# Splitting the normalised rows before a DMA transpose instead of after a TensorE transpose, in the last pass of a graph and mixture-of-experts layer

## What was changed

The normalised row is computed twice on ScalarE: as before in f32 (`x2`), and once more, from the same `x1`, straight into f16 (the high half, in SBUF). VectorE subtracts the two for the low half, in SBUF too. One DMA transpose on SyncE's queue, two tiles ahead, turns both halves into `xT`; the four TensorE transposes and the PSUM tile `cp_x` go, and `cp_z` gets a second buffer. On VectorE the search for the best two waits for the logits instead of for the GELU, which now comes behind it, and the stage lists of VectorE, ScalarE and GpSimd are put in another order. The power that gives the roots of the first norm (eight columns) is split into two of four columns; the second half is computed three tiles later (`ratios`).

```diff
+TO_32_BYTES = 4

...
-        xT_hi = a.sb("c_xT_hi", [P, R, D], F16)
-        xT_lo = a.sb("c_xT_lo", [P, R, D], F16)
+        x16 = keep.g[:].rearrange("p a n -> p (a n)").bitcast(F16).rearrange("p (b h n) -> p b h n", b=R, h=2)
+        a.at += TO_32_BYTES
+        xT = a.sb("c_xT", [P, R, 2, D], F16)
         hT_hi = a.sb("c_hT_hi", [P, R, HC], F16)
         hT_lo = a.sb("c_hT_lo", [P, R, HC], F16)
         x2 = m.sb("c_x2", [P, X, D])
...
         conf = a.sb("c_conf", [P, G, EXPERTS])
         hconf = a.sb("c_hconf", [P, X, EXPERTS])
         ps_a = m.ps("cp_a", [P, R, D])
-        ps_x = m.ps("cp_x", [P, D])
-        ps_z = m.ps("cp_z", [P, D])
+        ps_z = m.ps("cp_z", [P, R, D])
         ps_h = m.ps("cp_h", [P, D])
         ps_c = m.ps("cp_c", [P, 2 * D], F16)
         ps_o = m.ps("cp_o", [P, R, D])

         out_done = m.sems("c_out", R)
...

+                def transpose(t):
+                    b = t.slot(R)
+                    sp.wait_ge(sem["x_lo_ok"], t.n + 1)
+                    stand_alone(sp)
+                    if t.base >= R:
+                        sp.wait_ge(sem["z_ps"], t.n + 1 - R)
+                    stand_alone(sp)
+                    sp.dma_start_transpose(xT[:, b].rearrange("p a (k n) -> p (a k) n", k=KD),
+                                           x16[:, b].rearrange("p a n -> p (a n)")).then_inc(xT_in[b], 16)
+
                 def store(t):
                     r = t.rows()
                     sp.wait_ge(sem["o_ok"], t.n + 1)
                     sp.dma_start(out[bass.ds(t.n * P, r), :], ob[0:r, t.slot(R), :]
                                  ).then_inc(out_done[t.slot(R)], 16)

-                over_tiles(sp, X, [(9, load), (-10, store)])
+                over_tiles(sp, X, [(9, load), (2, transpose), (-10, store)])
                 for q in range(R):
                     sp.wait_ge(out_done[q], 16 * len(range(q, TILES, R)))

...

-                def x2_transposes(t):
-                    pe.wait_ge(sem["x2_ok"], t.n + 1)
-                    if t.base >= 1:
-                        pe.wait_ge(sem["xT_lo_ok"], t.n)
-                    for k in range(KD):
-                        last = nc.tensor.transpose(ps_x[:, k * P:(k + 1) * P],
-                                                   x2[:, t.slot(X), k * P:(k + 1) * P], keep.ident[:])
-                    last.then_inc(sem["xT_ps"], 1)
-
                 def first_layer(t):
                     b = t.slot(R)
-                    pe.wait_ge(sem["xT_lo_ok"], t.n + 1)
-                    if t.base >= 1:
-                        pe.wait_ge(sem["best_at_ok"], t.n)
-                    nc.tensor.matmul(ps_z[:, 0:ZC], f.ones[:], f.zb16[:], start=True, stop=False)
+                    if t.base >= R:
+                        pe.wait_ge(sem["gelu_ok"], t.n + 1 - R)
+                    nc.tensor.matmul(ps_z[:, b, 0:ZC], f.ones[:], f.zb16[:], start=True, stop=False)
+                    pe.wait_ge(xT_in[b], 16 * (t.uses(R) + 1))
                     for k in range(KD):
-                        for n, (xs, ws) in enumerate(((xT_hi, f.w1_hi), (xT_lo, f.w1_hi), (xT_hi, f.w1_lo))):
-                            last = nc.tensor.matmul(ps_z[:, 0:ZC], xs[:, b, k * P:(k + 1) * P], ws[:, k, :],
+                        for n, (half_of_x, ws) in enumerate(((0, f.w1_hi), (1, f.w1_hi), (0, f.w1_lo))):
+                            last = nc.tensor.matmul(ps_z[:, b, 0:ZC], xT[:, b, half_of_x, k * P:(k + 1) * P], ws[:, k, :],
                                                     start=False, stop=(k == KD - 1 and n == 2))
                     last.then_inc(sem["z_ps"], 1)

...

-                over_tiles(pe, X, [(-5, h_transposes), (0, first_layer), (1, x2_transposes), (-5, second_layer),
-                                   (7, attention)])
+                over_tiles(pe, X, [(-5, h_transposes), (0, first_layer), (-5, second_layer), (7, attention)])

             @block.vector
             def _(dve):
...

                 def low_x2(t):
                     b = t.slot(R)
-                    dve.wait_ge(sem["xT_hi_ok"], t.n + 1)
-                    nc.vector.tensor_tensor(xT_lo[:, b, :], ps_x[:], xT_hi[:, b, :], ALU.subtract
-                                            ).then_inc(sem["xT_lo_ok"], 1)
+                    dve.wait_ge(sem["x2_ok"], t.n + 1)
+                    dve.wait_ge(sem["x_hi_ok"], t.n + 1)
+                    nc.vector.tensor_tensor(x16[:, b, 1, :], x2[:, t.slot(X), :], x16[:, b, 0, :], ALU.subtract
+                                            ).then_inc(sem["x_lo_ok"], 1)

                 def best_two(t):
                     q = t.slot(X)
-                    dve.wait_ge(sem["gelu_ok"], t.n + 1)
+                    dve.wait_ge(sem["z_ps"], t.n + 1)
                     stand_alone(dve)
-                    nc.vector.max(best[:, q, :], ps_z[:, HC:ZC]).then_inc(sem["best_ok"], 1)
+                    nc.vector.max(best[:, q, :], ps_z[:, t.slot(R), HC:ZC]).then_inc(sem["best_ok"], 1)

                 def best_places(t):
                     q = t.slot(X)
                     dve.wait_ge(sem["best_ok"], t.n + 1)
                     stand_alone(dve)
-                    nc.vector.max_index(best_at[:, q, :], best[:, q, :], ps_z[:, HC:ZC]
+                    nc.vector.max_index(best_at[:, q, :], best[:, q, :], ps_z[:, t.slot(R), HC:ZC]
                                         ).then_inc(sem["best_at_ok"], 1)

                 def pick(t):
...
                     nc.vector.scalar_tensor_tensor(ob[:, b, :], x2[:, q, :], rs2[:, q:q + 1], x1[:, q, :],
                                                    ALU.mult, ALU.add).then_inc(sem["o_ok"], 1)

-                over_tiles(dve, X, [(-10, gain), (-5, low_h), (-10, finish), (6, add_attention), (0, best_two),
-                                    (1, low_x2), (0, best_places), (-5, add_experts),
-                                    (0, pick)])
+                over_tiles(dve, X, [(-10, gain), (-5, low_h), (-10, finish), (0, best_two), (0, best_places), (0, pick),
+                                    (6, add_attention), (-5, add_experts), (2, low_x2)])

             @block.scalar
             def _(act):
...

                 def high_x2(t):
-                    b = t.slot(R)
-                    act.wait_ge(sem["xT_ps"], t.n + 1)
+                    b, q, g = t.slot(R), t.slot(X), t.slot(X) // G
                     if t.base >= R:
-                        act.wait_ge(sem["z_ps"], t.n + 1 - R)
-                    nc.scalar.activation(xT_hi[:, b, :], ps_x[:], ACT.Copy).then_inc(sem["xT_hi_ok"], 1)
+                        act.wait_ge(xT_in[b], 16 * t.uses(R))
+                    nc.scalar.activation(x16[:, b, 0, :], x1[:, q, :], ACT.Identity, bias=shift1[:, q:q + 1],
+                                         scale=rs1[:, g, 0, q % G:q % G + 1]).then_inc(sem["x_hi_ok"], 1)

                 def gelu(t):
-                    act.wait_ge(sem["z_ps"], t.n + 1)
+                    act.wait_ge(sem["best_at_ok"], t.n + 1)
                     if t.base >= H:
                         act.wait_ge(sem["hT_ps"], t.n + 1 - H)
-                    nc.scalar.activation(hb[:, t.slot(H), :], ps_z[:, 0:HC], ACT.Gelu_apprx_tanh,
+                    nc.scalar.activation(hb[:, t.slot(H), :], ps_z[:, t.slot(R), 0:HC], ACT.Gelu_apprx_tanh,
                                          scale=f.z_unscale[:]).then_inc(sem["gelu_ok"], 1)

                 def tanh(t):
...
                     nc.scalar.activation(hT_hi[:, b, :], ps_h[:, 0:HC], ACT.Copy).then_inc(sem["hT_hi_ok"], 1)

-                over_tiles(act, X, [(-5, high_h), (-6, square2), (0, gelu), (1, high_x2), (6, square1), (0, tanh),
-                                    (2, norm1)])
+                over_tiles(act, X, [(-5, high_h), (-6, square2), (2, norm1), (2, high_x2), (0, tanh), (6, square1),
+                                    (0, gelu)])

             @block.gpsimd
             def _(pool):
...
                     nc.gpsimd.tensor_scalar(base1[:, 0, :], of_group(ssq1, t), (1 + EPS) * small / D ** 3,
                                             EPS * EPS * small, ALU.mult, ALU.add).then_inc(sem["base1_ok"], 1)
-                    nc.gpsimd.tensor_scalar(base1[:, 1, :], of_group(ssq1, t), 1.0 / D ** 3, EPS,
-                                            ALU.mult, ALU.add).then_inc(sem["base1_ok"], 1)
                     nc.gpsimd.tensor_scalar(down1[:], of_group(sum1, t), -1.0 / D, None, ALU.mult
                                             ).then_inc(sem["base1_ok"], 1)
-                    pool.wait_ge(sem["base1_ok"], g * 3 + 3)
-                    nc.gpsimd.tensor_tensor(rs1[:, at], base1[:], f.powers[:], ALU.pow).then_inc(sem["rs1_ok"], 1)
+                    pool.wait_ge(sem["base1_ok"], g * 2 + 2)
+                    nc.gpsimd.tensor_tensor(rs1[:, at, 0, :], base1[:, 0, :], f.powers[:, 0, :], ALU.pow
+                                            ).then_inc(sem["rs1_ok"], 1)
                     pool.wait_ge(sem["rs1_ok"], g + 1)
```

(27 more changed lines are left out.)

## The computation

```python
xn = _layernorm(x)
x = x + gnn(xn, edges) + linear_attention(xn)
# feed-forward part, on y = _layernorm(x)
xn = layer_norm(y, ln_g, ln_b)
logits = einsum('bsd,de->bse', xn, Wg)              # 8 experts
probs = softmax(logits)
top_p, top_i = top_k(probs, 2)
conf = top_p / top_p.sum(-1, keepdims=True)
h = gelu(einsum('bsd,edh->bseh', xn, W1) + b1)      # 8 x 32 hidden
o = einsum('bseh,ehd->bsed', h, W2) + b2
combined = einsum('bskd,bsk->bsd', take_along_axis(o, top_i[..., None], axis=2), conf)
x = x + layer_norm(y + combined, out_g, out_b)
```

## Where the time went without the edit

| 800 to 900 us of the trace | PE | DVE | ACT | POOL | DMA |
|---|---|---|---|---|---|
| busy, % | 100.0 | 88.8 | 75.4 | 83.8 | 33 |

### Its profile

How to read it: one execution, slowest core, us unless ns; L and a number is a source line. 1 busy time by engine, 2 the same in 40 slices (tenths; PEclk the granted TensorE clock), 3 DMA queues, 4 the chain that set the end, 5 groups by cost and what they waited for, 6 DMA issues and landing times. The chain is left out here.

```text
span 1074.7 us, 22120 instructions
## 1 busy us (share of the span) xinstructions
PE 992.1 (92%) x5589; PEld 539.1 (50%) x5589; DVE 804.5 (75%) x2130; ACT 722.6 (67%) x1603; POOL 583.0 (54%) x1062
## 2 busy tenths in 40 slices
PE   4899999999999999959999957999999999999983
PEld 3344444444444444424444433666666666666641
DVE  5677777777777777755565664578888889889886
ACT  4877777777777777635555424677777777777752
POOL 4444344333433343324444512678888888888892
PEclk9899999999999999989999979999999999999997
DMA  4598889888888888748888933223333333323112
GB/s 154 145 253 244 243 244 241 245 243 244 242 240 244 241 244 244 209 169 221 234 227 234 233 112 120 59 80 116 102 110 107 109 109 98 117 98 110 61 62 87
DMA packets 180740, 185.29 MB, mean 172 GB/s; under 512 B 101093, under 2 KB 103870, under 8 KB 180408
## 3 DMA queue, kind: packets, MB, share of 16 engines
q1 hardware_dynamic: 175092, 173.83, 54.3%
q0 software_dynamic: 5120, 10.50, 4.6%
q10 hardware_dynamic: 452, 0.10, 0.0%
HBM read 75.05 MB, written 88.51 MB: 152 GB/s over the span
## 5 line engine op out<-in xcount | busy, mean ns | idle before, releaser
L804 PE MATMUL ap_h<-w_hi,a_xT 128*128 128x512 f16 x632 | 191.3, 385 | 11.5 <-DVE w_lo L589 7.8
L818 PE MATMUL ap_qk<-w_hi,a_xT 128*128 128x512 f16 x632 | 188.1, 379 | 0.0
L386 POOL TENSOR_TENSOR a_q<-a_q,a_total 128x256 f32<-128x256 f32 x79 | 54.6, 691 | 133.9 <-DVE a_total L508 133.8
L804 PE MATMUL ap_h<-w_lo,a_xT 128*128 128x512 f16 x316 | 121.4, 384 | 0.0
L1731 PE MATMUL cp_o<-k_logits 128*128 128x512 f16 x474 | 117.7, 385 | 3.8 <-DVE k_logits L1784 3.8
L818 PE MATMUL ap_qk<-w_lo,a_xT 128*128 128x512 f16 x316 | 119.9, 379 | 0.0
L1697 PE MATMUL cp_z<-k_logits 128*128 128x264 f16 x948 | 119.6, 276 | 0.0
L1676 PE MATMUL cp_a<-k_logits,qT_hi 128*128 128x512 f16 x316 | 107.4, 384 | 3.7 <-PEq L1029 3.7
L1973 POOL TENSOR_TENSOR k_logits<-k_logits 128x512 f32<-128x512 f32 x79 | 108.3, 1371 | 1.6 <-ACT c_x L1820 1.5
L804 PEld LDWEIGHTS ap_h<-w_hi,a_xT 128*128 128x128 f16 x632 | 62.0, 99 | 87.7 <-DMA a_xT<-a_x 12.4
L1697 PEld LDWEIGHTS cp_z<-k_logits 128*128 128x128 f16 x948 | 92.6, 98 | 13.6
(11 more groups left out here) (306 smaller groups left out, 2528.9 us busy)
## 6 DMA issues: line engine op xcount, KB each, us to landing
a_x<-in_x SPq DMA_DIRECT2D x78, 256.0 KB, 3.0
x_table<-a_x SPq DMA_DIRECT2D x78, 256.0 KB, 2.1
y_table<-a_x SPq DMA_DIRECT2D x78, 256.0 KB, 2.0
c_y<-y_table SPq DMA_DIRECT2D x78, 256.0 KB, 2.7
out_x<-k_logits SPq DMA_DIRECT2D x78, 256.0 KB, 2.0
c_y<-x_table SPq DMA_DIRECT2D x40, 256.0 KB, 4.4
h_table<-a_h SPq DMA_DIRECT2D x39, 256.0 KB, 2.0
h_table<-g SPq DMA_DIRECT2D x39, 256.0 KB, 2.0
```

The source lines that it names most:

```text
L386: nc.gpsimd.tensor_tensor(heads(qb[:, q, :]), heads(qb[:, q, :]), total[:, t.slot(R), :].unsqueeze(2).to_broadcast([P, HEADS, SLICE]), ALU ...
L804: last = nc.tensor.matmul(ps_h[:, b, :], xT[:, b, half, k * P:(k + 1) * P], ws[:, k, D:2 * D], start=(k == 0 and n == 0), stop=(k == KD - ...
L818: last = nc.tensor.matmul(ps_qk[:, b, :], xT[:, b, half, k * P:(k + 1) * P], ws[:, k, 0:D], start=(k == 0 and n == 0), stop=(k == KD - 1 a ...
```

## Measured

Run time went up by 0.95%.

The changed kernel takes 1084.8 us, median of ten runs (1080.05 to 1089.75), against 1073.88 us for the kernel before on the same chips: a ratio of 1.0095, 95% interval 1.0077 to 1.0114. It is slower by about 10 us; 1058 us had been forecast. The profiled execution took 1084.66 us, its span is 1082.7 us.

The account below looks back on a forecast made before the run. TensorE bounded the last pass at 4.92 us per step; afterwards a VectorE-ScalarE ring was to hold 4.65 us. Saving 0.27 us over 75 tiles, 20 us, less about 3 us for pipeline filling, gave 1058 us, between 1042 and 1082.

Parts of the forecast that it names:

- the 20 us that had been forecast: Last pass: a step of 4.65 us, 0.27 us less over 75 tiles, was to save 20 us.
- TensorE would allow about 4.48 us per step: Last pass: without the four transposes of x2, TensorE alone would allow 4.48 us steps instead of 4.92, saving 33 us.
- GpSimd needs 4.22 us per tile: GpSimd's busy time per step in the last pass rises from 4.12 to 4.22 us.
- 0.5 us for such handovers: Estimated time for handovers and the pick, on top of 4.10 us of VectorE and ScalarE operations in each step.
- the forecast step of 4.65: Steady step of the last pass expected at 4.65 us, 0.27 us less than before.
- The low half costs as much reading SBUF as PSUM: VectorE's low half takes 0.69 us reading PSUM and, by estimate, as much reading SBUF.
- A ring of VectorE and ScalarE, turning once per step: Seven operations from low to high half of h, 4.10 us plus some 0.5 us, put the step at 4.65 us.
- The split of the roots as a cost: On GpSimd, two powers of 1.04 us replace one of 1.67 us per four tiles.
- The transpose's latency as the way to a slower result: Path through the transpose needs 7.7 of 9.3 us; 3 us queue delay gives about 1110 us; slower by over 0.3%: 0.17.
- a step of 5.3 us by the transpose: If loads and stores in the same queue delay the transpose by 3 us, the step becomes 5.3 us.
- 3 us had been forecast: While the pipeline fills, the transpose, landing 3.4 us after issue, takes back about 3 us of the gain.

## Afterwards

### Why the prediction was wrong

**The main cause.** The change moved one operand of VectorE's low half, 512 columns per tile, from PSUM to SBUF, and this stretches GpSimd, whose list of stages now sets the step. GpSimd's addition of 512 columns takes 1.27 us undisturbed and 1.73 beside the low half, its power of four columns 1.04 or 1.42. Its list took 19.8 us per four tiles, 4.95 us per tile, as much as TensorE's list before, and in 300 us it waited only 3.8 us for other engines, apart from the round trip for the tanh, which belongs to its own list. So the 20 us that had been forecast were not won. With that one operand taken from PSUM the changed kernel took 1069.1 us instead of 1084.8, and its ratio to the kernel before 0.9951 instead of 1.0147 with the low half in the same place but both operands in SBUF. And in the old kernel the same operand alone, moved from PSUM to SBUF, cost 13.9 us (1085.6 against 1071.7), more than the whole change. What put the changed kernel 10 us above the old one, and not level with it, lies in part in the steady step (5.00 against 4.94 us) and for the rest where the last pass fills and ends, 2.6 and 3.2 us more in the profiled executions: while it fills, TensorE waited 6.50 us for the first transpose. The longer end was not taken apart by a run.

A pair of operations in the trace of the changed kernel shows the order as well: when the addition started, the low half had 0.60 us left, and the addition lost 0.46; `gain`, VectorE's next operation, which started behind the addition, took 1.76 us instead of 0.74 and ended 0.56 us after it. With one operand in PSUM the low half cost the addition nothing: it took 1.27 us each time.

The Trainium skill, "SBUF — State Buffer", section "SBUF: two separate sides", names a port pair that VectorE and GpSimd share: a VectorE operation with two SBUF inputs takes it against a GpSimd operation that reads SBUF, whichever starts first keeps it for its whole instruction, and the other is blocked. The traces agree on which operations meet and on who waits (0.46 us lost where both operands lie in SBUF, none where one lies in PSUM). They differ a little in size: the addition lost 0.46 us of the 0.60 that the low half had left, not all of it.

**TensorE would allow about 4.48 us per step: right, as far as the runs reach.** The four transposes left its list, and with GpSimd's addition cut to 32 of its 512 columns TensorE was back on the chain that ended last, the step fell to 4.55 us, and the kernel took 1051.0 us. The gain was there, and GpSimd stood before it.

**GpSimd needs 4.22 us per tile: this step failed.** The forecast took GpSimd's busy time per step before, 4.12 us, and added 0.1 us for the split of one power, which gives the roots of the first norm, into two. It left all other operations of GpSimd as long as they were. Busy time in the changed kernel is 90% of a step of 5.00 us, 4.5 us, because the same operations last longer; the two powers of the first norm took 1.39 and 1.37 us, not 1.04. And a list is longer than its busy time: GpSimd's handovers from one operation to the next that reads its result, and the round trip for the tanh, leave it idle for the other tenth with nothing else to do. The forecast had allowed 0.5 us for such handovers on VectorE and ScalarE, and none on GpSimd. It is the stretching that broke the forecast: in the kernel before, the 300 us without the 24.4 us that GpSimd waited there for VectorE and ScalarE, the tanh apart, are 4.5 us per tile with all handovers, and the 0.1 us for the split would still have fitted into the forecast step of 4.65. The step came out at 5.00 us, 0.35 longer than forecast; over the 75 steady tiles of the forecast that is 26 us, about the whole of the 27 us by which 1058 was missed.

**The low half costs as much reading SBUF as PSUM: nearly right for VectorE, and beside the point.** It took 0.73 us against 0.69 in the changed kernel, and 0.80 in the old kernel with that operand alone moved. The price was paid on GpSimd; `gain` took no longer on average than before (0.99 against 1.00 us).

**A ring of VectorE and ScalarE, turning once per step, holds the step at 4.65 us: it did not, and where it lies stays open.** With the operand from PSUM the step was 4.72 us, close to it; but GpSimd's list still went round without much waiting in that run (most rounds 18.5 us, 4.6 per tile), so the ring was not what was measured. It can't be a fixed bound at 4.65 us, since with GpSimd's addition cut the step went to 4.55; `finish`, which the ring holds, was no shorter there (0.81 us against 0.75).

**The split of the roots as a cost: wrong by more than its sign.** With both roots in one power at the new place the kernel took 1107.9 us, 23 us more than with the split. In one step of four both norms' roots fall due, and with the eight-column power of 2.08 us in it 10.7 us pass between two calls of `weigh`, whose result TensorE needs every step; the longest step counted there, not the sum over four. In the kernel before, with the same power at its old place in the list, the longest such stretch was 9.2 us and the view of waits lists none of TensorE for `weigh`. Why the limit lies between the two was not taken apart by a run.

**The transpose's latency as the way to a slower result: wrong for the step, and too small for the filling.** It landed in 3.1 us (median; at most 4.9), and with a transpose that waits for nothing the undisturbed round stayed at 19.7 us. It costs 6.5 us in all (1078.3 against 1084.8), most of it while the pipeline fills, where 3 us had been forecast. The kernel did end on the slower side, to which a chance of 0.17 had been given, but the way named for it, a step of 5.3 us by the transpose, was not the one taken.

### What to carry to other kernels

Before an operand of a VectorE operation is moved from PSUM to SBUF, look at what GpSimd does at that time: in this kernel the move is cheap for VectorE (0.69 to 0.73 us, in the old kernel 0.80) and dear for GpSimd. An engine at 84% busy may have far less slack than its idle time when part of that lies in handovers inside its own stages; count the round of its list from start to start, and ask what it waits for that other work could fill. And where stages run once in several tiles, price the step in which they fall together, not the mean.

### What the runs showed of the hardware

- GpSimd's operations mostly come in two lengths, undisturbed and beside a VectorE operation with two SBUF operands, even when they are tiny: the power of four columns 1.04 or 1.42 us, the 256-column product 0.62 or 1.06, the 32-column addition 0.25 or 0.69.
- The loss goes by what the VectorE operation has left when GpSimd's starts. The 512-column addition took 1.72 us where the low half had 0.59 us left, 1.44 with 0.31 left and 1.33 with 0.20 left (the last two in the old kernel with the low half's operand moved to SBUF): each time the rest less 0.13 to 0.14 us. The one step of about 0.4 us comes from 0.59 us being left in most pairs.
- VectorE can pay too: `gain` took 1.76 us behind the stretched addition, 0.74 undisturbed. It did so before the change as well, and its mean stayed (1.00 and 0.99 us).
- The power's time is not in proportion to its width: eight columns 1.67 us undisturbed, four 1.04, so that two of four columns cost 0.41 us more than one of eight.
